# Cross-attention with top-32 selection: the probabilities turned in four groups of 32 rows, and a new order within the stages

**Trace summary.** One profiled execution on the slowest core, in us unless ns is written; L12 is line 12 of the kernel. 1 busy time (PEld: TensorE's weight loads), 2 busy tenths in 40 slices (PEclk: granted clock), 3 DMA queues, 4 the chain that ended last, 5 costly groups with the idle time before them and its releaser, 6 DMA issues. The chain is left out here.

```text
span 2648.4 us, 69628 instructions
## 1 busy us (share of the span) xinstructions
PE 2536.4 (96%) x26068; PEld 1813.6 (68%) x26068; DVE 2067.3 (78%) x7770; ACT 2109.1 (80%) x3198; POOL 128.4 (5%) x276
## 2 busy tenths in 40 slices
PE   6999999999999999999999999999999999948887
PEld 3777777777777777777777777777777776735564
DVE  4877777888778787777778887777877777859777
ACT  4888888888888888888888888888888887826772
POOL 0000000000000000000000000000000000010000
PEclk9999999999999999999999999999999999967998
DMA  2000000020000000010000000100000000010000
GB/s 92 8 10 9 9 9 9 5 70 8 8 9 9 8 9 9 25 56 9 9 9 5 7 9 7 53 27 8 9 9 9 9 9 5 4 68 1 2 7 10
DMA packets 43889, 42.49 MB, mean 16 GB/s; under 512 B 24032, under 2 KB 38528, under 8 KB 43648
## 3 DMA queue, kind: packets, MB, share of 16 engines
q1 hardware_dynamic: 43648, 40.18, 4.9%
HBM read 39.12 MB, written 1.05 MB: 15 GB/s over the span
## 5 line engine op out<-in xcount | busy, mean ns | idle before, releaser
L360 DVE MAX8 cand<-scores 128x8 f32<-128x128 f32 x4096 | 825.5, 277 | 242.9 <-issue 242.8
L404 DVE SCALAR_TENSOR_TENSOR probs<-scores,top,probs 128x1024 f32<-128x1024 f32 x512 | 646.8, 1292 | 154.6 <-POOLq L307 154.6
L500 ACT ACTIVATE probs<-scores,neg_max 128x1024 f32<-128x1024 f32 x512 | 590.1, 1164 | 1.8 <-DVE neg_max L380 1.8
L476 ACT ACTIVATE scores<-ring 128x1024 f32<-128x1024 f32 x512 | 503.9, 1025 | 15.6 <-PE ring L635 7.4
L635 PE MATMUL ring<-keys,q_x 64*128 64x512 f32 x2048 | 510.0, 617 | 5.7 <-issue 5.7
L658 PE MATMUL o_acc<-pt,values 128*64 128x128 f32 x8192 | 506.5, 277 | 0.0
L476 ACT ACTIVATE pt<-ring 128x1024 f32<-128x1024 f32 x512 | 498.8, 1038 | 6.2 <-PE ring L650 6.2
L604 PE MATMUL ring<-wv_x,ctx_sb 128*128 128x128 f32 x4096 | 492.8, 279 | 0.1
L604 PEld LDWEIGHTS ring<-wv_x,ctx_sb 128*128 128x128 f32 x4096 | 468.5, 192 | 27.4 <-issue 26.4
L596 PE MATMUL ring<-ctx_sb,wk_x 128*128 128x512 f32 x1024 | 467.8, 600 | 0.0
L658 PEld LDWEIGHTS o_acc<-pt,values 128*64 128x64 f32 x8192 | 444.8, 137 | 17.3
(11 more groups left out here) (184 smaller groups left out, 1522.9 us busy)
## 6 DMA issues: line engine op xcount, KB each, us to landing
ctx_sb<-ctx_t SPq DMA_DIRECT2D x16, 1024.0 KB, 5.2
wq_x<-w_pack SPq DMA_DIRECT2D x32, 128.0 KB, 2.4
wk_x<-w_pack SPq DMA_DIRECT2D x32, 128.0 KB, 2.3
wv_x<-w_pack SPq DMA_DIRECT2D x32, 128.0 KB, 2.1
wo_x<-w_out SPq DMA_DIRECT2D x32, 128.0 KB, 2.0
x_sb<-x SPq DMA_DIRECT2D x1, 1024.0 KB, 5.6
out<-x_out SPq DMA_DIRECT2D x8, 128.0 KB, 1.7
gate_in<-w_gate SPq DMA_DIRECT2D x1, 768.0 KB, 6.6
```

Source lines behind the costliest of these rows:

```text
L360: last = dve.max(cand[:, h, head, 8 * k:8 * k + 8], scores[:, h, head, k * GRP:(k + 1) * GRP])
L404: dve.scalar_tensor_tensor(out=probs[:, head, chunk], in0=scores[:, par, head, chunk], scalar=top[:, par, head, TOPK - 1:TOPK], in1=probs[ ...
L476: return act.activation(dst, src, ACT.Copy)
L500: act.activation(probs[:, head, chunk], scores[:, par, head, chunk], ACT.Exp, bias=neg_max[:, par, head:head + 1], scale=float(D) ** -0.5, ...
```

**Starting point.**

- time, median of 3 runs: 2650.13 us (2649.63 to 2656.3)
- the profiled execution: 2650.19 us, span 2648.4 us
- PE busy: 2536.4 us (96%), 26068 matmuls
- PE weight loads busy: 1813.6 us (68%)
- DVE busy: 2067.3 us (78%)
- ACT busy: 2109.1 us (80%)
- turning (L650), matmuls: 8192, 319.1 us busy
- copies of what was turned (ACT, L476, pt): 512, 498.8 us busy

**Task.**

```python
q = (x @ Wq).reshape(b, t, H, D).transpose(0, 2, 1, 3)
k = (mem_keys @ Wk).reshape(b, s, H, D).transpose(0, 2, 1, 3)
v = (mem_values @ Wv).reshape(b, s, H, D).transpose(0, 2, 1, 3)
q = q * inv_temp.reshape(1, H, 1, 1)
scores = jnp.einsum('bhtd,bhsd->bhts', q, k) / sqrt(D)
full_attn = jax.nn.softmax(scores, axis=-1)
threshold = jax.lax.top_k(scores, TOPK)[0][..., -1:]
sparse_attn = full_attn * (scores >= threshold)
sparse_attn = sparse_attn / (jnp.sum(sparse_attn, axis=-1, keepdims=True) + 1e-08)
out = jnp.einsum('bhts,bhsd->bhtd', sparse_attn, v)   # the value of attn in the reference
return out.transpose(0, 2, 1, 3).reshape(b, t, INNER) @ Wo
```

**Modification.**

`turn` now turns both chunks of a stage in one go: each block of 128 keys of a head is turned by four transposes of 32 rows instead of two of 64, and row group r writes to bank r % 2 of tile r // 2, so it fills both tiles of the stage together and signals both at the end. ScalarE's copy puts the groups of 32 columns back in place. The order in which TensorE issues the parts of a stage, and that in which ScalarE takes them and does its exponentials (e), is now given by tables; P comes after T in some stages and before it in others, and K, V and X come between in some. The K projection of chunk 1 leaves the prologue for stage 0 of the first window.

```diff
+STAGES = ((("S", "K1", "P", "T", "V3"), ("S", "X0", "K2", "T", "P"), ("S", "K3", "T", "P"), ("S", "P", "T")),
+          (("S", "P", "T", "V0", "X0"), ("S", "P", "T", "V1"), ("S", "K0", "T", "P"), ("S", "V2", "P", "T")))
+
+TAKES = ((("S0", "S1", "e", "K1", "e", "T", "e", "V3"), ("S0", "e", "S1", "X0", "K2", "T", "e"),
+          ("S0", "e", "S1", "K3", "T", "e"), ("S0", "S1", "e", "T")),
+         (("S0", "S1", "e", "T", "e", "V0", "X0"), ("S0", "S1", "e", "T", "e", "V1", "e"),
+          ("S0", "S1", "K0", "T", "e"), ("S0", "S1", "e", "e", "V2", "T")))
+LAST_STAGES = ((("T", "P", "X0", "V3"), ("T", "P"), ("T", "P"), ("T", "P")),
+               (("X0", "T", "P"), ("T", "P"), ("T", "P"), ("P",)))
...
-PROLOGUE = [("N", 0, c) for c in range(2)] + [("Q", 0, 0), ("K", 1, 0), ("K", 1, 1)]
+PROLOGUE = [("N", 0, c) for c in range(2)] + [("Q", 0, 0), ("K", 1, 0)]
...
             for stage in range(STEPS // 2):
+                for what in takes_of(g)[h][stage]:
+                    if what == "e":
+                        if unit_there(g, h, 1):
+                            exponentials(w - 1, 1 - h, done)
+                        done += 1
+                        continue
+                    if what == "T":
+                        for i in range(2):
+                            use = ("T", h, 2 * stage + i)
+                            if there(g, use):
+                                _, c = turned_at(h, 2 * stage)
+                                act.wait_ge(ring_full, at(g, use) + 1)
+                                copy(pt[:, c % 4:c % 4 + 2, :].rearrange("p j (n r q) -> p r (j n) q", r=4, q=P // 4)
+                                     [:, 2 * i:2 * i + 2],
+                                     ring[slot_of(g, use)][:].rearrange("p (r n q) -> p r n q", r=2, q=P // 4))\
+                                    .then_inc(ring_free, 1)
+                        continue
+                    kind, n = what[0], int(what[1])
+                    use = (kind, h, 2 * stage + n) if kind == "S" else (kind, h, n)
                     if there(g, use):
+                        src = ring[slot_of(g, use)][:]
+                        if kind == "X":
+                            mixed(g, h)
+                        else:
+                            act.wait_ge(ring_full, at(g, use) + 1)
+                            if kind == "S":
+                                s = use[2]
+                                ins = copy(scores[:, h, :, s * CH:(s + 1) * CH], src.rearrange("p (a n) -> p a n", a=2))
+                            elif kind == "K":
+                                ins = copy(keys[:, n * WIDE_CH:(n + 1) * WIDE_CH], src)
+                            else:
+                                ins = copy(values[:, n * 8:(n + 1) * 8, :].rearrange("p a d -> p (a d)"), src)
+                            ins.then_inc(ring_free, 1)
+                    if what == "S0" and stage == 0 and unit_there(g, h, 3):
...
-        def turn(c, slot):
-            for head in range(2):
-                for k in range(CH // P):
-                    key, dst = c * CH + k * P, (head * (CH // P) + k) * D
-                    for half in range(2):
-                        rows = slice(half * D, (half + 1) * D)
-                        ins = pe.transpose(ring[slot][:, half * CH + dst:half * CH + dst + D],
-                                           probs[rows, head, key:key + P], ident[rows, rows])
+        def turn(c, slots):
+
+            for n in range(2 * 2 * CH // P):
+                head, key = n // (CH // P) % 2, (c + n // (2 * CH // P)) * CH + n % (CH // P) * P
+                for r in range(4):
+                    rows, dst = slice(r * P // 4, (r + 1) * P // 4), r % 2 * CH + n * P // 4
+                    ins = pe.transpose(ring[slots[r // 2]][:, dst:dst + P // 4], probs[rows, head, key:key + P],
+                                       ident[rows, rows])
             return ins
 
...
-                for s in both:
-                    use = ("S", h, s)
-                    if there(g, use):
-                        begin(g, use)
-                        if isinstance(g, int) and g == 0 and h == 0 and s in (4, 6):
-                            pe.wait_ge(ring_free, at(g, ("K", 0, s // 2)) + 1)
-                        score(g, h, s, slot_of(g, use), with_mask).then_inc(ring_full, 1)
-                for s in both:
-                    use = ("T", h, s)
-                    if there(g, use):
-                        back, c = turned_at(h, s)
-                        begin(g, use)
-                        pe.wait_ge(masked, 8 * (w + back) + 2 * (c // 2) + 2)
-                        pe.sem_inc(turn_begun, 1)
-                        turn(c, slot_of(g, use)).then_inc(ring_full, 1)
-                if unit_there(g, h, 2):
-                    for c in (2 * stage, 2 * stage + 1):
-                        pe.wait_ge(ring_free, turned_use(g, h, c) + 1)
-                        multiply(h, c).then_inc(pv_done, 1)
-                for use in extras_at(h, stage):
-                    further(g, h, use)
+                for what in stages_of(g)[h][stage]:
+                    if what == "S":
+                        for s in both:
+                            use = ("S", h, s)
+                            if there(g, use):
+                                begin(g, use)
+                                if isinstance(g, int) and g == 0 and h == 0 and s in (2, 4, 6):
+                                    pe.wait_ge(ring_free, at(g, ("K", 0, s // 2)) + 1)
+                                score(g, h, s, slot_of(g, use), with_mask).then_inc(ring_full, 1)
+                    elif what == "T":
+                        uses = [("T", h, s) for s in both]
+                        if there(g, uses[1]):
+                            back, c = turned_at(h, both[0])
+                            begin(g, uses[1])
+                            pe.wait_ge(masked, 8 * (w + back) + 2 * (c // 2) + 2)
+                            pe.sem_inc(turn_begun, 1)
+                            turn(c, [slot_of(g, use) for use in uses]).then_inc(ring_full, 2)
+                    elif what == "P":
+                        if unit_there(g, h, 2):
+                            pe.wait_ge(ring_free, turned_use(g, h, stage) + 1)
+                            for c in both:
+                                multiply(h, c).then_inc(pv_done, 1)
+                    else:
+                        further(g, h, (what[0], h, int(what[1])))

```

More of the change, by code:

```diff
@@ L46, in turned_at, with last, stages_of, takes_of @@
     return (-2, s + 2) if s < 6 else (-1, s - 6)
[L52 to L66, removed]
+STAGES = ((("S", "K1", "P", "T", "V3"), ("S", "X0", "K2", "T", "P"), ("S", "K3", "T", "P"), ("S", "P", "T")),
+          (("S", "P", "T", "V0", "X0"), ("S", "P", "T", "V1"), ("S", "K0", "T", "P"), ("S", "V2", "P", "T")))
+TAKES = ((("S0", "S1", "e", "K1", "e", "T", "e", "V3"), ("S0", "e", "S1", "X0", "K2", "T", "e"),
[3 rows of a table added]
+LAST_STAGES = ((("T", "P", "X0", "V3"), ("T", "P"), ("T", "P"), ("T", "P")),
+               (("X0", "T", "P"), ("T", "P"), ("T", "P"), ("P",)))
+LAST_TAKES = ((("S0", "T", "X0", "e", "e", "V3", "e", "e"), ("T", "e", "e"), ("T", "e", "e"), ("T",)),
+              (("S0", "X0", "T"), ("T",), ("T",), ("T",)))
+def last(g):
+    return isinstance(g, int) and g >= PAIRS
+def stages_of(g):
+    return LAST_STAGES if last(g) else STAGES
+def takes_of(g):
+    return LAST_TAKES if last(g) else TAKES
 KEEPS = {4: (0, 1), 5: (2,), 6: (3,)}
@@ L82, in use_there, with pair_uses @@
     return w <= UNIT_COUNT + 2
-def pair_uses():
+def pair_uses(g):
     uses = []
@@ L88, in pair_uses @@
         for stage in range(STEPS // 2):
-            uses += [(kind, h, s) for kind in "ST" for s in (2 * stage, 2 * stage + 1)]
-            uses += extras_at(h, stage)
+            for what in stages_of(g)[h][stage]:
+                if what in "ST":
+                    uses += [(what, h, s) for s in (2 * stage, 2 * stage + 1)]
+                elif what != "P":
+                    uses.append((what[0], h, int(what[1])))
     return uses
-ORDER = pair_uses()
+ORDER = pair_uses(0)
 USES = len(ORDER)
 assert USES % 3 == 0
-PROLOGUE = [("N", 0, c) for c in range(2)] + [("Q", 0, 0), ("K", 1, 0), ("K", 1, 1)]
+PROLOGUE = [("N", 0, c) for c in range(2)] + [("Q", 0, 0), ("K", 1, 0)]
 INDEX = {}
@@ L101 @@
 for _g in range(PAIRS + 2):
-    for _use in ORDER:
+    for _use in pair_uses(_g):
         if use_there(_g, _use):
@@ L523, in one_window @@
             w = window(g, h)
+            done = 0
             for stage in range(STEPS // 2):
-                both = (2 * stage, 2 * stage + 1)
-                for s in both:
-                    use = ("S", h, s)
-                    if there(g, use):
[L529 to L532, removed]
+                for what in takes_of(g)[h][stage]:
[17 more added lines that the diff above has]
+                    use = (kind, h, 2 * stage + n) if kind == "S" else (kind, h, n)
```

(7 more changed lines are left out.)

**Outcome.** Run time went up by 1.6%.

The changed kernel takes 2693.77 us (2690.79 to 2696.95) against 2650.82 us before: a ratio of 1.0162, with a 95% interval from 1.0148 to 1.0176, so 43 us slower.

A forecast was written before the change was run, and what follows sets the result against it. TensorE was taken to set the time, the change touching only the 1.17 us turning: 256 x (1.29 - 1.17) = 31 us more gave 2681 us, range 2568 to 2790 us, with chance 0.50 for slower by over 0.3%.

The forecast's parts named there:

- TensorE sets the time, and there are 256 turnings: Steady stretch: TensorE's matmul groups follow one another without idle time; 64 units of 4 stages give 256 turnings of 1.17 us.
- ScalarE follows whenever it gets its tiles: Steady stretch: ScalarE, 80% busy over the span, keeps up as long as it gets its ring slots.
- 128 instructions at 17 ns make a turning 1.29 us long, 31 us in all: Turning: 128 instructions would take 2.13 us; with a little under half sent ahead, 1.29 us remain against 1.17, 31 us more.
- The strongest way to the other side: Turning: issue is no limit; 16 sets at 53 ns take 0.85 us, saving 82 us, 2568 us; faster given 0.42.
- The gap between the two chunks goes: Turning: the short gap around 1010.54, where the second chunk seems to wait for the first scores' ring slot, disappears.
- Multiplying and scores keep their instructions, so the order costs nothing: Rest of a stage: multiplying and scores keep their instructions; no time was added for them.
- Nothing counted for the tiles that two chunks need together: Before a turning: needing both slots free can add waits; with three slots counted as nothing, only widening the range upwards.

**Why the forecast of 2681 us was right about the direction, and wrong about the cause.**

**The cause as measured.** The change costs 43 us (2693.77 us against 2650.82 us). The larger part comes from filling two tiles together and handing both over at the end, the smaller part from the new order within the stages, and nothing that the runs can tell apart from their spread comes from the number of row groups:

- With the new order, the old turning by 64 rows, and each tile signalled when its own chunk was turned, the kernel took 2666.45 us, 13 us more than the kernel before beside it (2653.56 us). This is the price of the order.
- With both tiles signalled together at the end, all else the same, it took 2696.55 us: 30 us more.
- With the four groups of 32 rows in place of the two of 64, which is the changed kernel, it took 2693.77 us: 3 us less, within the spread of the runs.

As the change lays the four row groups out, they fill both tiles side by side, so neither can be handed over early. Whether four row groups could fill one tile after the other was not tried.

Per pair of heads the steady loop grew from 71.27 us to 72.51 us. Three terms make that up, each read from start-to-start times in the two traces:

- Neighbours, about +1.0 us. In these traces TensorE loses up to 0.1 us on either side of a change from one tiling of the array to another. Scores and turning by 64 rows were neighbours with the same tiling in every stage; now scores are followed by something else, and take 1.92 us instead of 1.82 us (seven of eight). Values and keys are no longer projected back to back (+0.18 us and +0.22 us); the mixed step gives 0.09 us back. Moving nothing but the multiplication between scores and turning in the kernel before showed the same 0.10 us, and moving it between values and keys showed the 0.38 us of the projections.
- Waits for ScalarE, +0.67 us. One turning now fills two of the three tiles and hands both over at its end. At two places of a pair scores come right behind it, and the group behind them begins 0.3 us later, since the second half of the scores needs the first tile copied.
- The turning itself, -0.40 us: eight times 1.12 us instead of 1.17 us, without the waits above.

The sum is about 1.25 us, and 29 pairs of it make 36 us; some 8 us more lie in the first and last windows, and were not taken apart.

**TensorE sets the time, and there are 256 turnings:** right. The terms above add up on TensorE's timeline; but that ScalarE follows whenever it gets its tiles missed the 0.67 us in a pair that TensorE waits for its copies.

**128 instructions at 17 ns make a turning 1.29 us long, 31 us in all:** wrong, and this was the whole sum. It took 1.12 us. The 64 transposes began 15.6 ns apart, 7.8 ns per instruction, and with two of the four row groups left out, half as many instructions, the group still took 1.12 us. The 17 ns that I had read from the trace of before were not the price of an instruction but a quarter of the time of a pair of transposes (12 in 0.40 us, 67 ns a pair). The count of instructions and the time of the work were both in that figure, and I read one as the other. Besides, the 1.29 us took some 40% of the 2.13 us as sent ahead, a share that no row gave. The term should have been -13 us.

**The strongest way to the other side, that a set of four takes 53 ns and 82 us are saved:** wrong in the size that mattered. The 82 us also compared 16 bare sets (0.85 us) with the 1.17 us from start to start, which hold about 0.1 us of handing over behind the last transpose: 16 sets of 62.5 ns are 1.0 us, and the turning took 1.12 us. A set of four took 62.5 ns, and a pair of 64-row transposes, in the new order, took 62.5 ns as well. Four groups of half the rows do the same work in the same time as two. What stayed the same in both is the weight load of 128 columns in each row group. The Trainium skill's page "TensorE: Matmul & The Clock Gate", section "LDWEIGHTS (loading the stationary operand)", says that a load's time goes by its columns and not by its rows. The traces agree with that: for transposes, a load of 32 rows by 128 columns took 137 ns on average and one of 64 rows by 128 columns 139 ns; for plain matmuls on all 128 rows, a load of 128 columns took 192 ns and one of 64 columns 138 ns. That these loads set the 62.5 ns was not tried, for instance with fewer columns; it stays an inference.

**The gap between the two chunks goes:** right, and what the turning gains needs no new row groups. With the old row groups and only the multiplication moved in between, the eight turnings of a pair took 8.96 us, as eight of 1.12 us do. The two sums are made up differently, so that they are equal is chance: six of those eight took 1.15 us (the gap gone) and two, with scores of the same tiling behind them, 1.05 us.

**Multiplying and scores keep their instructions, so the order costs nothing:** wrong, by about 28 us in 29 pairs. The trace of before showed it: scores to turning 1.82 us, values to keys 3.68 us but values to scores 3.77 us. The Trainium skill's page "TensorEngine Tiling (Array Packing)", section "Key Properties", says that a change of tiling mode drains the engine; the 0.10 us behind the scores fit that.

**Nothing counted for the tiles that two chunks need together:** wrong, and the step that matters most: in the old turning, handing both tiles over together cost 30 us, and in the changed kernel the waits are 0.67 us in a pair, 19 us in 29 pairs. With the order of before and the new turning it is far worse: turning begins 0.62 us later behind the scores in every stage, and the kernel took 2792.83 us.

So it was luck that 2681 us came near 2693.77 us: a term that does not exist (31 us of instructions) stood in the place of the neighbours (about 28 us in 29 pairs), the waits (about 19 us), the first and last windows (about 8 us) and the turning's gain (12 us).

**What to carry to other kernels.**

Before splitting row-tiled transposes further, look at what each row group does per turn: as long as every group still loads 128 columns, more and smaller groups gave nothing here. List the neighbours of each group of matmuls by tiling and price each change (0.1 us here); a new order is not free even if every group keeps its instructions. And when one group of matmuls fills several buffers of a short ring, fill one after the other and signal each as soon as it is full, or its consumer idles and the next producer waits: this was worth 30 us here, more than the whole price of the new order.

**What the runs showed of the hardware.**

- A pair of transposes of 64 rows and a set of four of 32 rows both took 62.5 ns at a granted clock of 1.00; two groups of 32 rows alone took no less.
- TensorE took in weight loads and matmuls at 7.8 ns per instruction for 1.0 us without slowing.
- Going from row-tiled scores to another tiling costs 0.10 us (1.92 us against 1.82 us); from turning by 64 rows to scores (same tiling) 1.05 us start to start, to values or multiplying 1.14 us.
- The group behind a change pays too: keys took 3.53 us behind values (both on the whole array) and 3.63 us behind anything else.
